# Causal attention in a fused vision tower: heads in pairs on row groups, two images as row halves

## The diff under test

The scores of two heads are computed together, in alternation, each from its own 32 rows into its own bank; the mask of slots 4 to 11 covers the diagonal blocks alone; the projections of both images read the two halves of the transposed input, 64 rows each, instead of all 128 rows with zero-padded weights; transposes are issued two heads at a time; ScalarE's and VectorE's copies of them move to other places in the slots; VT has three buffers instead of two.

```diff
-    w_img = sb("w_img", [128, 2, 3 * 128])
-    VT = [sb(f"vt{k}", [128, 4, 4, 32]) for k in range(2)]
+    VT = [sb(f"vt{k}", [128, 4, 4, 32]) for k in range(3)]
...
         def copy_v(t, u):
             act.wait_ge(S["v_mm"], t + 1)
-            wait(act, "pv_mm", 3 * (t - 1))
+            wait(act, "pv_mm", 3 * (t - 2))
...
...
+                if n % 2 == 0 and n < 3 and has(t - 1):
+                    copy_probs(t - 1, u + 1, n + 9)
+                if n % 2 == 0 and n >= 3 and has(t):
+                    copy_probs(t, u, n - 3)
                 if has(t):
                     exponents(t, n)
                 if n == 4 and has(t - 1):
                     copy_yt(t - 1, 1)
                 if n == 8 and has(t):
                     copy_yt(t, 0)
-                if n % 2 == 0 and n < 3 and has(t - 1):
-                    copy_probs(t - 1, u + 1, n + 9)
-                if n % 2 == 0 and n >= 3 and has(t):
-                    copy_probs(t, u, n - 3)
...
         def scores(t, u, n):
-            wait(pe, "exp_ready", 12 * t + (n - 2))
-            nc.tensor.matmul(pS[n % 3][:], ident_b[:], mask_b[:, min(part, 1), :], start=True, stop=False)
-            r = slice(32 * head, 32 * head + 32)
+            wait(pe, "exp_ready", 12 * t + (n - 1))
+            duo = [(pS[n % 3], slice(32 * head, 32 * head + 32)), (pS[(n + 1) % 3], slice(32 * head + 32, 32 * head + 64))]
             q, k = QC[u % 2], KR[u % 2]
+            for dst, r in duo:
+                if part == 0:
+                    nc.tensor.matmul(dst[:], ident_b[:], mask_b[:, 0, :], start=True, stop=False)
+                else:
+                    diagonal = dst[:].rearrange("p (i b f) -> p i b f", i=2, b=2)[:, :, 1]
+                    nc.tensor.matmul(diagonal, ident_b[:], mask_b[:, 0, 0:256], start=True, stop=False, skip_group_check=True)
             if part == 0:
                 for m in range(4):
                     o = 256 * (m // 2)
-                    last = nc.tensor.matmul(pS[n % 3][:, 128 * m:128 * m + 128], q[m % 2][r, o:o + 128], k[m % 2][r, o:o + 128],
-                                            start=False, stop=(m == 3))
+                    for dst, r in duo:
+                        last = nc.tensor.matmul(dst[:, 128 * m:128 * m + 128], q[m % 2][r, o:o + 128], k[m % 2][r, o:o + 128],
+                                                start=False, stop=(m == 3))
             else:
                 o = 256 * (part - 1)
                 for i in range(2):
-                    last = nc.tensor.matmul(pS[n % 3][:, 256 * i:256 * i + 256], q[i][r, o + 128:o + 256], k[i][r, o:o + 256],
-                                            start=False, stop=(i == 1))
-            last.then_inc(S["scores_ready"], 1)
+                    for dst, r in duo:
+                        last = nc.tensor.matmul(dst[:, 256 * i:256 * i + 256], q[i][r, o + 128:o + 256], k[i][r, o:o + 256],
+                                                start=False, stop=(i == 1), skip_group_check=True)
+            last.then_inc(S["scores_ready"], 2)
...
-        def project(dst, i, which, done):
-            nc.tensor.matmul(dst[:], w_img[:, i, 128 * which:128 * which + 128], URT[:], start=True, stop=True).then_inc(S[done], 1)
+        def project(which, done):
+            for dst, r in ((pB, slice(0, 64)), (pA, slice(64, 128))):
+                last = nc.tensor.matmul(dst[:], w_in[r, 128 * which:128 * which + 128], URT[r, :], start=True, stop=True)
+            last.then_inc(S[done], 2)
...
+        def use_q(t):
             pe.wait_ge(S["vt_ready"], t + 1)
-            project(pA, 1, 0, "q_mm")
+            project(0, "q_mm")
-        def use_k0(t):
+        def use_k(t):
             pe.wait_ge(S["qc_ready"], 2 * t + 2)
-            project(pA, 0, 1, "k_mm")
...
+            wait(pe, "x1_ready", t - 1)
+            project(1, "k_mm")
+        def use_ks(t):
+            pe.wait_ge(S["kc_ready"], 2 * t + 2)
+            project(2, "k_mm")
...
...
-                if has(t):
+                if n % 2 == 0 and has(t):
                     scores(t, u, n)
-                if n < 3 and has(t - 1):
-                    transpose_probs(t - 1, n + 9)
-                if n >= 3 and has(t):
-                    transpose_probs(t, n - 3)
+                if n % 2 == 0:
+                    for m in (n - 4, n - 3):
+                        if has(t - (m < 0)):
+                            transpose_probs(t - (m < 0), m % 12)
-                for m, use in ((3, use_v), (3, use_q0), (4, use_q1), (6, use_k0), (7, use_ks0), (8, use_k1), (9, use_ks1)):
+                for m, use in ((3, use_v), (3, use_q), (7, use_k), (9, use_ks)):
...
...
                     if n == 8:
+                        key_cos(t + 1, 1)
+                    if n == 9:
                         key_sin(t + 1, 0)
                         rotate_key(t + 1, u + 1, 0)
-                        key_cos(t + 1, 1)
-                    if n == 9:
+                    if n == 10:
                         key_sin(t + 1, 1)
                         rotate_key(t + 1, u + 1, 1)
-                if n % 2 == 1 and n < 3 and has(t - 1):
-                    copy_probs(t - 1, u + 1, n + 9)
-                if n % 2 == 1 and n >= 3 and has(t):
-                    copy_probs(t, u, n - 3)
+                if n % 2 == 0 and n < 4 and has(t - 1):
+                    copy_probs(t - 1, u + 1, n + 8)
+                if n % 2 == 0 and n >= 4 and has(t):
+                    copy_probs(t, u, n - 4)
```

More of the change, by code:

```diff
@@ L1242, in gpsimd @@
         nc.gpsimd.memset(eps_rms[:], RMS_EPS).then_inc(S["prep_pool"], 1)
-        for k in range(2):
+        for k in range(3):
             nc.gpsimd.memset(VT[k][:], 0.0).then_inc(S["prep_pool"], 1)
@@ L1307, in scalar @@
             nc.scalar.activation(mask_b[:, k], half[:], ACT.Copy).then_inc(S["prep_act"], 1)
-        act.wait_ge(S["prep_pool"], 4)
+        act.wait_ge(S["prep_pool"], 5)
         def squares(t, u):
@@ L1352, in copy_v @@
             act.wait_ge(S["v_mm"], t + 1)
-            wait(act, "pv_mm", 3 * (t - 1))
-            nc.scalar.activation(VT[u % 2][:, :, :, 0:16], pA[:, 0:256].rearrange("p (q g f) -> p q g f", q=4, g=4),
+            wait(act, "pv_mm", 3 * (t - 2))
+            nc.scalar.activation(VT[t % 3][:, :, :, 0:16], pA[:, 0:256].rearrange("p (q g f) -> p q g f", q=4, g=4),
                                  ACT.Copy).then_inc(S["vt_ready"], 1)
@@ L1407, in tensor @@
         pe.wait_ge(S["prep_act"], 3)
-        pe.wait_ge(S["prep_dve"], 7)
+        pe.wait_ge(S["prep_dve"], 4)
         def scores(t, u, n):
@@ L1467, in values @@
                     moving = PTS[(4 * (u % 2) + 4 * part + head) % 8][:, 128 * b:128 * b + 128]
-                    last = nc.tensor.matmul(pYT[32 * head:32 * head + 32, o:o + 128], VT[u % 2][:, 2 * j + kb, 2 * i + head // 2, :],
+                    last = nc.tensor.matmul(pYT[32 * head:32 * head + 32, o:o + 128], VT[t % 3][:, 2 * j + kb, 2 * i + head // 2, :],
                                             moving, start=first, stop=final)
@@ L1491, in use_v @@
             pe.wait_ge(S["urt_ready"], t + 1)
-            wait(pe, "kc_ready", 2 * t)
+            wait(pe, "ks_ready", 2 * t)
             wait(pe, "rl_ready", t - 2)
@@ L1496, in use_v @@
             last.then_inc(S["v_mm"], 1)
-        def project(dst, i, which, done):
-            nc.tensor.matmul(dst[:], w_img[:, i, 128 * which:128 * which + 128], URT[:], start=True, stop=True).then_inc(S[done], 1)
-        def use_q0(t):
-            project(pB, 0, 0, "q_mm")
-        def use_q1(t):
+        def project(which, done):
[3 more added lines that the diff above has]
+        def use_q(t):
             pe.wait_ge(S["vt_ready"], t + 1)
-            project(pA, 1, 0, "q_mm")
+            project(0, "q_mm")
         def use_wo(t):
@@ L1520, in use_wo @@
             last.then_inc(S["wo_mm"], 1)
-        def use_k0(t):
+        def use_k(t):
             pe.wait_ge(S["qc_ready"], 2 * t + 2)
-            project(pA, 0, 1, "k_mm")
-        def use_ks0(t):
             wait(pe, "x1_ready", t - 1)
[L1528 to L1536, removed]
+            project(1, "k_mm")
+        def use_ks(t):
+            pe.wait_ge(S["kc_ready"], 2 * t + 2)
+            project(2, "k_mm")
         def use_ft(t):
@@ L1541, in use_ft @@
             if has(t + 2):
-                pe.wait_ge(S["kc_ready"], 2 * t + 6)
+                pe.wait_ge(S["ks_ready"], 2 * t + 6)
             transpose_four(pA, XR, "ft_mm")
@@ L1580, in vector @@
                                     ALU.mult).then_inc(S["prep_dve"], 1)
[L1581 to L1586, removed]
         def statistics(t, u):
@@ L1663, in rotate_query @@
         def rotate_query(t, u, i):
-            dve.wait_ge(S["q_mm"], 2 * t + (i + 1))
+            dve.wait_ge(S["q_mm"], 2 * t + 2)
             wait(dve, "scores_ready", 12 * (t - 1))
@@ L1668, in key_cos @@
         def key_cos(t, i):
-            dve.wait_ge(S["k_mm"], 4 * t + (1 if i == 0 else 3))
```

(7 more changed lines are left out.)

## The computation

```python
def _L0_ffn_ref(x, ...):                 # x: (images, T, 64), NH=4 heads of HD=16, NKV=2
    h = _rmsnorm(x, ln1_w)
    q = (h @ wq.T).reshape(Bx, Tx, NH, HD).transpose(0, 2, 1, 3)
    k = (h @ wk.T).reshape(Bx, Tx, NKV, HD).transpose(0, 2, 1, 3)
    v = (h @ wv.T).reshape(Bx, Tx, NKV, HD).transpose(0, 2, 1, 3)
    q = q * cos + _rotate_half(q) * sin
    k = k * cos + _rotate_half(k) * sin
    k, v = jnp.repeat(k, NREP, axis=1), jnp.repeat(v, NREP, axis=1)
    scores = jnp.einsum('bhtd,bhsd->bhts', q, k) / jnp.sqrt(jnp.float32(HD))
    scores = jnp.where(causal[None, None], scores, jnp.float32(-1e+30))
    att = jax.nn.softmax(scores, axis=-1)
    y = jnp.einsum('bhts,bhsd->bhtd', att, v).transpose(0, 2, 1, 3).reshape(Bx, Tx, Cx)
    x = x + y @ wo.T
    # then a router and the top 2 of 8 experts, each silu(x @ w1.T) * (x @ w3.T) @ w2.T
```

## Where the time went without the edit

| | |
|---|---|
| time, median of 3 runs | 606.5 us (605.78 to 610.22) |
| profiled execution: its own time | 607.91 us |
| profiled execution: span of the slowest core | 606.1 us |
| spans of the 8 cores | 593.9 to 606.1 us |
| mean granted TensorE clock of the cores | 0.916 to 0.933 |
| TensorE (PE) busy | 500.6 us, 83% |
| VectorE (DVE) busy | 393.7 us, 65% |
| ScalarE (ACT) busy | 310.7 us, 51% |
| GpSimd (POOL) busy | 287.0 us, 47% |

### Profiler output for the unedited kernel

How to read it: one execution, slowest core, us unless ns; L and a number is a source line. 1 busy time by engine, 2 the same in 40 slices (tenths; PEclk the granted TensorE clock), 3 DMA queues, 4 the chain that set the end, 5 groups by cost and what they waited for, 6 DMA issues and landing times.

```text
span 606.1 us, 11359 instructions; the slowest of 8 cores (593.9 to 606.1 us)
## 1 busy us (share of the span) xinstructions
PE 500.6 (83%) x4076; PEld 279.7 (46%) x4076; DVE 393.7 (65%) x759; ACT 310.7 (51%) x688; POOL 287.0 (47%) x262
## 2 busy tenths in 40 slices
PE   1888988898886948467999999999687895999877
PEld 0444454454543437445667576766332332333232
DVE  2644988898898867747584956856756842344332
ACT  3776867776753424223576665756634341343332
POOL 0067567557222202432354454444466773787566
PEclk9999999999999966659799999978889998999998
DMA  8950034300000011000100010034133826366671
GB/s 235 336 205 2 17 124 140 121 23 1 2 2 2 1 39 46 1 1 17 56 2 2 1 36 2 1 100 129 44 96 80 181 53 177 116 179 165 172 194 32
DMA packets 23096, 47.48 MB, mean 78 GB/s; under 512 B 8064, under 2 KB 8320, under 8 KB 22016
## 3 DMA queue, kind: packets, MB, share of 16 engines
q1 hardware_dynamic: 23040, 46.75, 27.0%
HBM read 43.46 MB, written 1.18 MB: 74 GB/s over the span
## 4 chain that ended last, share of the span: by engine, by line
PE 31%; DVE 8%; DMA 7%; issue 5%; POOL 3%; ACT 3%; SPq 2%; DVEq 0%; POOLq 0%; ACTq 0%
DMA d_gate_slots<-gate_lines 6%; PE bank L2005 5%; PE bank L1432 5%; PE bank L1446 4%; PE bank L1500 4%; PE bank L2020 3%; PE bank L1427 2%; PE bank L1421 2%; PE bank L1468 1%; POOL d_hidden L1955 1%; SPq L1925 1%; ACT d_silu L1972 1%; PE bank L1519 1%; DMA gate_lines<-c_gt_rows 1%; PE bank L1495 1%
## 5 line engine op out<-in xcount | busy, mean ns | idle before, releaser
L2005 PE MATMUL bank<-h,d_wsb 64*128 64x512 f32 x352 | 96.3, 659 | 18.4 <-DVE d_hidden L2056 9.7
L1972 ACT ACTIVATE d_silu<-bank 128x512 f32<-128x512 f32 x88 | 52.5, 598 | 105.9 <-PE bank L2005 105.1
L1955 POOL TENSOR_TENSOR d_more_hidden<-d_more_hidden,d_gate_slots 128x512 f32<-128x512 f32 x56 | 71.8, 1299 | 50.0 <-DMA d_gate_slots<-gate_lines 32.5
L1251 POOL TENSOR_TENSOR c_pr<-c_pr,c_rsum 128x512 f32<-128x512 f32 x48 | 50.5, 1055 | 78.6 <-DVE c_rsum L1634 78.6
L1336 ACT ACTIVATE c_pr<-bank,c_mx 128x128 f32<-128x128 f32 (+1 forms) x128 | 52.7, 424 | 46.6 <-DVE c_mx L1627 46.5
L2056 DVE TENSOR_TENSOR d_more_hidden<-d_silu,bank 128x512 f32<-128x512 f32 x56 | 38.3, 686 | 50.5 <-ACT d_silu L1972 50.5
L2005 PEld LDWEIGHTS bank<-h,d_wsb 64*128 64x128 f32 x352 | 30.2, 197 | 68.5 <-DVE d_more_hidden L2056 28.6
L1627 DVE TENSOR_REDUCE c_mx<-bank 128x2 f32<-128x512 f32 (+1 forms) x48 | 32.8, 686 | 36.9 <-PE bank L1432 29.0
L628 DVE TENSOR_TENSOR a_prod<-bank,a_q 128x512 f32<-128x512 f32 x64 | 43.7, 685 | 15.5 <-PE bank L532 15.0
L386 ACT ACTIVATE a_wbc<-bank 128x512 f32<-128x512 f32 x64 | 34.6, 594 | 34.6 <-PE bank L554 34.6
L636 DVE TENSOR_TENSOR a_vw<-bank,a_wbc 128x512 f32<-128x512 f32 x64 | 43.3, 677 | 4.5 <-ACT a_wbc L386 2.0
(11 more groups left out here) (238 smaller groups left out, 1057.7 us busy)
## 6 DMA issues: line engine op xcount, KB each, us to landing
d_gate_slots<-gate_lines SPq DMA_DIRECT2D x64, 256.0 KB, 9.2
a_x<-in_x SPq DMA_DIRECT2D x4, 2048.0 KB, 13.1
a_early<-in_x SPq DMA_DIRECT2D x3, 2048.0 KB, 27.9
d_gate_slots<-gate_lines SPq DMA_DIRECT2D x40, 84.0 KB
a_early<-in_x SPq DMA_DIRECT2D x4, 512.0 KB, 9.9
h<-c_ft SPq DMA_DIRECT2D x16, 128.0 KB, 5.6
d_gate_slots<-gate_lines SPq DMA_DIRECT2D x16, 88.0 KB
d_gate_slots<-gate_lines SPq DMA_DIRECT2D x8, 172.0 KB
```

The costliest lines, as they stand in the source:

```text
L1251: nc.gpsimd.tensor_tensor(p, p, each(RSUM[n % 4][:, 0:segments], 512 // segments), ALU.mult).then_inc(S["probs_ready"], 1)
L1955: nc.gpsimd.tensor_tensor(hidden_rows, hidden_rows, GATE[n], ALU.mult).then_inc(S["hg_ready"], 1)
L1972: nc.scalar.activation(SG[k][:], pH1[k][:], ACT.Silu).then_inc(S["silu_ready"], 1)
L2005: last = nc.tensor.matmul(dst[:], wsb[rows, cols], F2[u][rows, :], start=True, stop=True)
```

## A guess before measuring

TensorE was taken to bound the kernel in this stage. Savings of 9 us a group, 36 us in four, would mostly go to a new loop (35 us a group against 34.4), leaving 3 us gained: 604 us, range 586 to 624.

## Timing with the edit

The kernel now needs 7.1% more time.

The changed kernel takes 649.15 us (median of 4 runs, 648.6 to 651.13) against 606.14 us before: 1.071 times as long, 95% interval 1.064 to 1.078. It is 43 us slower. Now and then an execution of any kernel here runs longer, with the cores of a die at a lower clock, and ratios and intervals leave these out.

| | before | after |
|---|---|---|
| profiled execution: its own time | 607.91 us | 649.32 us |
| span of the slowest core | 606.1 us | 647.5 us |
| mean granted TensorE clock of the cores | 0.916 to 0.933 | 0.839 to 0.854 |
| TensorE busy | 500.6 us | 510.4 us |
| ScalarE busy | 310.7 us | 309.7 us |

The account below looks back on a forecast made before the run.

Parts of the forecast that it names:

- Two heads' scores stream together: Causal attention: paired heads' scores run together like the expert stage's half-height matmuls, saving about 6.4 us per group.
- Scores of a pair, eight transposes, ScalarE's copy and the exponential make a loop: Causal attention: a pair's scores wait for the exponential two heads before; one turn takes 4.4 or 5.0 us.
- The waits for the copies of V and Y: Each group: query projection waiting for V's copy adds about 3 us, output projection and its copy about 2.3.
- the sum of the loop: Per group: turns give 27.6 us; with values, query and output projections 35 us, against the old 34.4.
- durations at the full clock for the whole stage: Causal attention: turns summed from the profile's row lengths, 4.4 and 5.0 us each, giving 35 us a group.
- the rival: Gaps on TensorE lower the clock, loop's matmuls double for part of the stage: end at 622 us; slower 0.35.
- The reason given for a low clock, gaps on TensorE: Gaps bring the clock down, as where it is 0.74 with TensorE busy 14.9 of 20 us.

Follow-up runs that it names:

- pairs alone: Changed kernel with full-height projections over zero-padded weights and the mask over all 512 columns again; pairs, order, moved copies and third VT kept: 649.22 us.

## Looking back

### Why the prediction was wrong

It forecast 604 us, in a range of 586 to 624, from a sum at the full clock: 36 us of TensorE work taken away, and nearly all of it given back to a new loop. The kernel took 649 us. **The main cause is the granted clock of TensorE in the causal attention: 1.00 from 320 to 400 us on all cores before, 0.64 to 0.68 after.** There most of its matmuls take twice their time (sixteen score records 2.01 us against 1.09), and a group of images 44.8 and 51.1 us against 34.4. Of the 27.1 us that these two groups lost, up to 27.0 are TensorE's pieces of the chain at half clock, by an estimate from their lengths at the full clock.

- **"Two heads' scores stream together."** Right: eight score records took 1.06 us at the full clock, what four took before. The Trainium skill, "TensorEngine Tiling (Array Packing)", "Gotcha 1: PSUM Pressure", says that different row tiles write to different banks; the two heads here do, and the trace shows the overlap.
- **"Scores of a pair, eight transposes, ScalarE's copy and the exponential make a loop."** Right in kind. ScalarE waited 34.9 of 80 us for transposes to copy. With that copy put back behind the exponential alone, the kernel took 632.5 us. The waits for the copies of V and Y that the sum had are there as well.
- **What the sum of the loop left out.** In slot 8 ScalarE's square roots stand between two exponentials and reload its tables twice, 1.28 us each, and the next group's keys are ready late: TensorE waited 4.0 us for them once. Before, these were hidden behind TensorE's own work: from 300 to 400 us it waited 0.3 us for another engine. Now TensorE has a gap here in each group, and at about 324, 369 and 419 us the clock fell in it. The Trainium skill, "ScalarE: Activation LUTs", "What ACT_TABLE_LOAD costs", has about 1283 ns for such a load, and the trace agrees.
- **The step that failed: durations at the full clock for the whole stage.** The low clock was only the rival, "for part of the stage", with 622 us and a chance of 0.35 for slower. It came back through the whole stage: on the slowest core five falls from 320 to 420 us, and after the one at 369 us 44 us without the full clock. Full-height work put in the gaps, 176 matmuls of no use, raised the clock from 0.67 to 0.87 and took the time to 628.4 us; the same matmuls with 16 columns did nothing (651.0 us). So the clock is a cause, not a symptom: by itself it is worth at least 21 us of the 43.
- **The reason given for a low clock, gaps on TensorE, was right for most falls and left out the return.** From 320 to 390 us the clock fell 180 times, over all cores and kernels here, each time with a gap on TensorE beside it or shortly ahead. (Just behind, at 395 to 398 us, two cores of the kernel before with the short mask alone fell with no gap in the profile.) How long it then stayed low did not go by gaps. In the kernel before, with no gap added, reading 64 rows per projection in place of 128 (the other 64 multiplied zeros) took 668 to 710 us: every core came into the stage at half clock, as before the edit, but was back only at 333 to 440 us in place of 298 to 310, with TensorE busy 140 of 140 us at 0.50 on the slowest. With pairs undone but those projections (two by two) and the short masks kept, 667.6 us: one gap of 1.0 us, then 65 us at 0.50 with 64.5 busy. And the filler with 32 rows in place of 128 kept TensorE busier (75.1 against 71.4 of 80 us), left the clock at 0.61, and took 709.0 us. The Trainium skill, "TensorE: Matmul & The Clock Gate", "What's actually happening", says that the gate goes by how busy TensorE has been recently. The falls agree with that; the returns, measured by the profile's busy time, do not, and the measurement decides: how much of the array a matmul uses counted.

So the change costs the kernel its clock in two ways. Pairs finish the 32-row scores in half the time and then wait for ScalarE, and beside these gaps the clock falls. Half-height projections and short masks use less of the array, and the clock takes longer to come back; how much of that is the masks' was not told apart. Each way alone was enough for the loss or more: pairs alone 649.2 us, half rows alone 668 us and up. How the 43 us of the full change divide between loop and clock is not settled by a run: the filler shows at least 21 us for the clock, the estimate from the chain would give it nearly all in the two groups that it covers. With the filler in and the copy put back it took 625.3 us, and the filler's own share of the path, some 31 us of the chain, stands in what is left. That the loop at the full clock would only have broken even, as the sum said, agrees with that estimate, but no run shows it.

### What to carry to other kernels

Where TensorE is the bottleneck at the full clock, work taken off it is worth its time only if the clock stays; read the granted clock of the stage beside its busy time, both before and after, and test a packed or shortened matmul by itself. Read the clock in short stretches: where it falls, look for a gap, and where it comes back late, look at what TensorE computes meanwhile. "Useless" full-height work (zero-padded rows, a mask over zeros) can be what holds the clock, so cut it last, and only with something dense in its place. When an order is changed to pair work, follow one turn through every engine at once, with the rare items (square roots and their table loads, copies for other products), since a stage whose slack was hidden behind a full TensorE has none to spare afterwards.

### What the runs showed of the hardware

- TensorE was fully busy for 140 us and stayed at 1.2 GHz (0.50, from 300 to 440 us on core 6 of the kernel before with half-height projections), while another core of the same execution, running the same program, was back at 2.4 GHz before 340 us. The spans of the cores were 614.8 to 667.8 us.
- With full-height projections all eight cores were back at 2.4 GHz by 310 us, with half-height ones at 333 to 440 us, from the same low clock at 290 to 295 us.
- A single gap of 1.0 us stood where the clock fell from 1.00 to 0.50 (pairs undone, core 2, at 328 us), and it was 68 us until the full clock was back. Without a gap in the profile the clock fell on two cores of the kernel before with the short mask (5.00 of 5 us busy on both sides, at 396 us on core 3).
- Filler matmuls of the same columns and count, in the same places, gave a clock of 0.87 with 128 rows and 0.61 with 32 (and a semaphore more), and times of 628.4 and 709.0 us.
- Score records of two heads, on 32 rows each and into two banks, overlapped fully: 8 in 1.06 us, where 4 took 1.06 us.
